# Hot embedding rows picked by two planes over groups of 4 or 5 rows, the row chosen by a mask

### What does this kernel compute?

```python
B, S, F, D, K = 2048, 16, 39, 16, 16
# rows of the tables: 12500, 1250, 1250, 125000, 1000, 1250, 12500, 1000,
#                     12500, 125000, 1000, 12500, 1250, 1000, 125000, 1000
e = jnp.stack([tbl_0[ids[:, 0]], ..., tbl_15[ids[:, 15]]], axis=1)      # (B, 16, 16)
# interaction of x0 = e (16 fields) and xl = r_x0 (39 fields):
A = jnp.repeat(e, 39, axis=1)
Bm = jnp.repeat(r_x0, 16, axis=2).reshape(B, 16 * 39, D)
z = jnp.einsum("bnh,bnd,nk,khd,kd->bkh", A, Bm, alpha, w, hv[..., 0])
h = jnp.concatenate([z.reshape(B, -1), dense_ctx], axis=1)
h = jnp.maximum(h @ W_top1 + b_top1, 0.0)     # 512
h = jnp.maximum(h @ W_top2 + b_top2, 0.0)     # 256
y = h @ W_top3                                # 1
```

### Which lines change?

The 8 or 10 places of a hot table are split in two groups of 4 or 5 (`G = 2`). The ids are divided by 4 or 5 on VectorE, so that a plane marks the group, not the place; a half needs two planes instead of ten. TensorE multiplies each plane with all places of the group at once (64 or 80 columns), once for each of the three bf16 parts, and adds parts and groups up in PSUM. What comes out holds 4 or 5 candidate rows for each id; VectorE multiplies them with a mask of the place within the group, made at the start for all halves, and adds up over the places. The picks of a half go in three fills of 512 columns, alternating between the two banks. All eight halves pick nine fields. ScalarE no longer subtracts the partition's offset from the ids; `make_plane` does it as the first of two operations. The remainders of both packs of tables are formed on VectorE, not by TensorE with a negated identity.

```diff
-NPLANE = 9
+G = 2
+GROUP = {f: KT[f] // G for f in HOT}
+KINDS = [[1, 2, 5, 12], [4, 7, 10, 13, 15]]
+PLACES = [GROUP[fs[0]] for fs in KINDS]
...
+        parts = sb("parts", [TP, 3, KT_ALL, D], bf16)
+        onehot = sb("onehot", [TP, 2, G, len(HOT), HB], bf16)
...
+            def make_plane(n, g, pack=None):
...
+                nc.vector.tensor_scalar(onehot[:, n % 2, g, lo:hi, :], ids_b[0:TP, n % 2, lo:hi, :],
+                                        row_of[0:TP, 0:1], float(g), ALU.subtract, ALU.is_equal).then_inc(hot_made, 1)
+            def keep_rows(i):
+                n, tiles, kinds = FILLS[i]
...
+                        made = nc.vector.tensor_tensor(masked[:, i % 2, cols].rearrange("p (f m d) -> p f m d", m=m, d=D),
+                                                       o_bank[i % 2][:, cols].rearrange("p (f m d) -> p f m d", m=m, d=D), on, ALU.mult)
+                made.then_inc(rows_masked, 1)
+                dve.wait_ge(rows_masked, i + 1)
...
                         made = nc.vector.tensor_reduce(dst, src, AX.X, ALU.add)
                 made.then_inc(rows_kept, 1)
+            def group_ids(at, lo, hi):
+                nc.vector.tensor_scalar(ids_q[:, lo:hi], ids_hot[:, lo:hi], inverse[:], -0.45, ALU.mult, ALU.add).then_inc(ids_scaled, 1)
+                dve.wait_ge(ids_scaled, at + 1)
+                nc.vector.tensor_scalar(ids_half[:, lo:hi], ids_q[:, lo:hi], ROUND, -ROUND, ALU.add, ALU.add).then_inc(ids_cast, 1)
...
+            for g in range(G):
+                make_plane(0, g, 0)
+            split_off(0, 0)
+            make_mask(0, 0, 2)
+            split_off(0, 1)
+            for g in range(G):
+                make_plane(0, g, 1)
...
+            keep_rows(0)
+            keep_rows(1)
+            for n in range(2):
+                split_off(1, n)
+            make_mask(1, 2, NT)
...
-            def take_row_off(n):
-                act.wait_ge(in_ids_b[n], 16)
...
+            def pick_rows(i):
+                n, tiles, kinds = FILLS[i]
...
+                if i >= 2:
+                    pe.wait_ge(rows_masked, i - 1)
+                at, first = 0, True
+                for kind, cut in enumerate(kinds):
+                    m, fs = PLACES[kind], KINDS[kind][cut]
+                    for tile in tiles:
+                        for f in fs:
+                            for g in range(G):
+                                for part in range(3):
+                                    made = nc.tensor.matmul(o_bank[i % 2][:, at:at + m * D], onehot[:, n % 2, g, HOT.index(f), tile * P:(tile + 1) * P],
+                                                            parts[:, part, KT_AT[f] + g * m:KT_AT[f] + (g + 1) * m, :], start=first,
+                                                            stop=g == G - 1 and part == 2, skip_group_check=True)
+                                    first = False
+                            at += m * D
+                made.then_inc(rows_picked, 1)
-            def rest_sums(n):
-                    for ks, left in TABLES_LEFT:
-                        nc.tensor.matmul(left, ident[0:TP, 0:TP], table[:, ks, :], start=True, stop=False, skip_group_check=True)
-                for ks, left in TABLES_LEFT:
-                    made = nc.tensor.matmul(left, neg_ident[:], parts[:, ks, n, :], start=False, stop=True, skip_group_check=True)
```

More of the change, by code:

```diff
@@ L36, with runs @@
 PACK_K = [sum(KT[f] for f in pack) for pack in PACKS]
[L38 to L58, removed]
+G = 2
+GROUP = {f: KT[f] // G for f in HOT}
+KINDS = [[1, 2, 5, 12], [4, 7, 10, 13, 15]]
+PLACES = [GROUP[fs[0]] for fs in KINDS]
+OF_KIND = slice(HOT.index(KINDS[0][0]), HOT.index(KINDS[0][-1]) + 1)
+assert HOT[OF_KIND] == KINDS[0] and all(GROUP[f] == PLACES[kind] for kind in range(2) for f in KINDS[kind])
+MASK_AT = [0, len(KINDS[0]) * PLACES[0]]
+N_MASK = MASK_AT[1] + len(KINDS[1]) * PLACES[1]
+N_PLACES = max(PLACES)
+SIZES = [(0, len(HOT), -G), (0, len(HOT), -1)]
+ROUND = float(3 << 22)
+def runs(fs):
+    found, at = [], 0
+    while at < len(fs):
+        end = at + 1
+        while end < len(fs) and (end == at + 1 or fs[end] - fs[end - 1] == fs[at + 1] - fs[at]):
+            end += 1
+        found.append((at, end - at, fs[at + 1] - fs[at] if end > at + 1 else 1))
+        at = end
+    return found
+FILLS = []
+FIRST_FILLS = {}
+for _n in range(8):
+    _fills = ([((_t,), (slice(0, 3), slice(0, 1))) for _t in range(2)] + [((_t,), (slice(3, 4), slice(1, 5))) for _t in range(2)]
+              if _n == 0 else
+              [((_t,), (slice(0, 4), slice(1, 4))) for _t in range(2)] + [((0, 1), (slice(0, 0), slice(0, 5, 4)))])
+    FIRST_FILLS[_n] = len(FILLS)
+    FILLS += [(_n, *fill) for fill in _fills]
+FIRST_FILLS[8] = len(FILLS)
 UH = FT
@@ L78 @@
 NPROD = 4
-NPLANE = 9
 Y_TILES, QT = 4, 32
-GATHERED = [[[f for f in fs if f not in HOT[:end_hot(n)]] for fs in ([0, 1, 2, 3, 4, 5, 6], [13, 14, 15], [7, 8, 9, 10, 11, 12])] for n in range(NH)]
+GATHERED = [[[f for f in fs if f not in HOT] for fs in ([0, 1, 2, 3, 4, 5, 6], [13, 14, 15], [7, 8, 9, 10, 11, 12])] for n in range(NH)]
 FILL_PACK = [max([p for p, pack in enumerate(PACKS[:2]) for f in pack if f < top]) for top in (7, 16, 16)]
@@ L116, with planes_by @@
 BEFORE = -1
[L118 to L124, removed]
-for _n in range(1, NH):
[L126 to L135, removed]
+PLANE_STEPS = {1: [1, 1], 2: [4, 5], 3: [7, 8], **{n: [UH * (n - 1) - 4, UH * (n - 1) - 3] for n in range(4, NH)}}
+PICK_STEPS = {1: [2, 2, 3], 2: [6, 7, 7], 3: [9, 10, 11], **{n: [UH * (n - 1) - 2, UH * (n - 1) - 1, UH * (n - 1)] for n in range(4, NH)}}
+KEEP_STEPS = {1: [2, 3, 3], 2: [7, 8, 8], 3: [10, 11, 12], **{n: [UH * (n - 1) - 1, UH * (n - 1), UH * (n - 1) + 1] for n in range(4, NH)}}
+PLANES, PICKS, KEEPS = {}, {}, {}
+for _n in range(1, NH):
+    for _g in range(G):
+        PLANES.setdefault(PLANE_STEPS[_n][_g], []).append((_n, _g))
+    for _i in range(3):
+        PICKS.setdefault(PICK_STEPS[_n][_i], []).append(FIRST_FILLS[_n] + _i)
+        KEEPS.setdefault(KEEP_STEPS[_n][_i], []).append(FIRST_FILLS[_n] + _i)
+def planes_by(n):
+    return G * (n + 2)
 def kept_at(n, p):
-    return p + 1 if n == 0 else n + 2
+    return 2 * p + 2 if n == 0 else FIRST_FILLS[n + 1]
 PE_IDS = 4
@@ L213, in program @@
         id8 = sb("id8", [len(HOT), len(HOT)], fp32)
+        of_kind = sb("of_kind", [len(HOT), 1], fp32)
+        inverse = sb("inverse", [len(HOT), 1], fp32)
+        places = sb("places", [P, N_PLACES], fp32)
+        ids_q = sb("ids_q", [len(HOT), B], fp32)
+        id_q = sb("id_q", [P, NT, len(HOT)], fp32)
+        id_r = sb("id_r", [P, NT, len(HOT)], fp32)
+        mask = sb("mask", [P, NT, N_MASK], fp32)
+        masked = sb("masked", [P, 2, 512], fp32)
         alpha_r = sb("alpha_r", [P, 2, FT, K], fp32)
@@ L239, in program @@
         assert at_win + n_win <= NPROD * HP * HB
[L240 removed]
+        rests = [[prod[0:TP, 1, n * PACK_K[0] * D:(n + 1) * PACK_K[0] * D].rearrange("p (k d) -> p k d", d=D) for n in range(2)],
+                 [spare[0:TP, at_win + n_win + n * PACK_K[1] * D:at_win + n_win + (n + 1) * PACK_K[1] * D].rearrange("p (k d) -> p k d", d=D) for n in range(2)]]
+        assert at_win + n_win + 2 * PACK_K[1] * D <= NPROD * HP * HB
         zeros = sb("zeros", [P, 512], bf16)
[L242 removed]
         tower = sb("tower", [P, 10 * HB], fp32)
@@ L426, in _ @@
         def _(dve):
[L427 to L445, removed]
+            def make_plane(n, g, pack=None):
+                lo, hi = (0, len(HOT)) if pack is None else (N_FIRST * pack, N_FIRST if pack == 0 else len(HOT))
+                if g == 0 and n >= PE_IDS:
+                    dve.wait_ge(in_ids_b[n], 16)
+                elif g == 0:
+                    dve.wait_ge(t_emptied, FIRST_JOBS if pack == 0 else last_ids(n) + 1)
+                if g == 0 and n >= 2:
+                    dve.wait_ge(rows_picked, FIRST_FILLS[n - 1])
+                nc.vector.tensor_scalar(onehot[:, n % 2, g, lo:hi, :], ids_b[0:TP, n % 2, lo:hi, :],
+                                        row_of[0:TP, 0:1], float(g), ALU.subtract, ALU.is_equal).then_inc(hot_made, 1)
@@ new lines, in keep_rows @@
+            def keep_rows(i):
+                n, tiles, kinds = FILLS[i]
+                lo, nt = 2 * n + tiles[0], len(tiles)
+                dve.wait_ge(rows_picked, i + 1)
+                if i in (0, FIRST_FILLS[1]):
+                    dve.wait_ge(mask_made, 1 if i == 0 else 2)
+                if i >= 2:
+                    dve.wait_ge(rows_kept, i - 1)
+                at = 0
+                for kind, cut in enumerate(kinds):
+                    m, fs = PLACES[kind], KINDS[kind][cut]
+                    if len(fs) == 0:
+                        continue
+                    step = cut.step or 1
+                    size = len(fs) * m * D
+                    for tile in range(nt):
+                        cols = slice(at * nt + tile * size, at * nt + (tile + 1) * size)
```

(116 more changed lines are left out.)

61 lines of the change are left out of this document (22 added, 39 removed).

### What does the profiler show before the change?

One profiled execution on the slowest core, in us unless ns is written; L12 is line 12 of the kernel. 1 busy time (PEld: TensorE's weight loads), 2 busy tenths in 40 slices (PEclk: granted clock), 3 DMA queues, 4 the chain that ended last, 5 costly groups with the idle time before them and its releaser, 6 DMA issues.

```text
span 193.9 us, 6045 instructions
## 1 busy us (share of the span) xinstructions
PE 178.2 (92%) x2630; PEld 136.3 (70%) x2630; DVE 153.2 (79%) x173; ACT 76.0 (39%) x212; POOL 119.6 (62%) x120
## 2 busy tenths in 40 slices
PE   6469697899599998999999999999999999999994
PEld 2258585486469867796878778877887696686682
DVE  3568933956969999999999999999999878868000
ACT  3285609502643216347143715443340252350232
POOL 1877877841835787777777777777777777500000
PEclk9999969579889999999999999999999999999999
DMA  4986946921969997597469576848672760000000
GB/s 72 344 252 95 257 166 219 118 79 20 229 184 406 240 395 216 120 326 247 110 169 348 174 189 161 328 130 214 209 254 49 183 223 10 7 0 3 0 0 0
DMA packets 14578, 32.70 MB, mean 169 GB/s; under 512 B 6499, under 2 KB 10448, under 8 KB 11472
## 3 DMA queue, kind: packets, MB, share of 16 engines
q1 hardware_dynamic: 9717, 29.95, 51.0%
q0 software_dynamic: 3712, 0.96, 5.0%
q10 hardware_dynamic: 1124, 1.43, 2.3%
HBM read 32.28 MB, written 0.05 MB: 167 GB/s over the span
## 4 chain that ended last, share of the span: by engine, by line
PE 72%; ACT 2%; issue 1%; DVE 0%
PE bank L773 18%; PE bank L700 15%; PE bank L706 14%; PE bank L728 12%; PE bank L761 5%; PE bank L693 4%; PE bank L714 1%; PE bank L752 1%; PE bank L686 0%; ACT tower L546 0%; ACT ids_b L540 0%; ACT e_cols L569 0%; ACT tower L548 0%; DVE e L446 0%; ACT y_rows L552 0%
## 5 line engine op out<-in xcount | busy, mean ns | idle before, releaser
L420 POOL DMA_INDIRECT e<-tbl_dram,ids_all x116 | 119.4, 1029 | 48.4 <-issue 33.2
L509 DVE TENSOR_TENSOR prod<-x,bank 128x2048 f32<-128x2048 f32 x40 | 91.0, 2277 | 10.9 <-issue 7.2
L437 DVE TENSOR_SCALAR onehot<-ids_b 125x2304 bf16<-125x2304 f16 (+5 forms) x90 | 52.2, 627 | 1.5 <-ACT ids_b L540 1.0
L728 PEld LDWEIGHTS bank<-parts,onehot 125*128 125x128 bf16 x1248 | 36.6, 98 | 7.7 <-issue 3.3
L773 PE MATMUL bank<-prod,m_w 128*32 128x256 f32 x640 | 41.0, 395 | 0.1
L728 PE MATMUL bank<-parts,onehot 125*128 125x48 bf16 x1248 | 38.1, 187 | 2.1 <-ACT parts L597 1.6
L700 PE MATMUL bank<-tower,w_z 128*128 128x256 f32 x128 | 31.4, 390 | 0.0
L706 PE MATMUL bank<-tower,w 128*128 128x256 f32 x128 | 30.5, 381 | 0.1
L773 PEld LDWEIGHTS bank<-prod,m_w 128*32 128x32 f32 x640 | 19.5, 113 | 14.1 <-issue 4.1
L700 PEld LDWEIGHTS bank<-tower,w_z 128*128 128x128 f32 x128 | 23.1, 190 | 5.2 <-ACT tower L602 2.3
L706 PEld LDWEIGHTS bank<-tower,w 128*128 128x128 f32 x128 | 23.3, 192 | 3.4 <-ACT tower L546 0.5
(11 more groups left out here) (47 smaller groups left out, 67.0 us busy)
## 6 DMA issues: line engine op xcount, KB each, us to landing
x<-x_dram SPq DMA_DIRECT2D x16, 1024.0 KB
x<-x_dram SPq DMA_DIRECT2D x16, 512.0 KB
ids_b<-ids_half_dram SPq DMA_DIRECT2D x4, 576.0 KB, 6.7
e<-tbl_dram,ids_all POOLq DMA_INDIRECT x116, 3.5
prod<-windows_c_dram ACTq DMA_DIRECT2D x1, 768.0 KB, 6.5
prod<-windows_c_dram ACTq DMA_DIRECT2D x1, 512.0 KB, 4.6
w_z<-w_z_dram SPq DMA_DIRECT2D x1, 512.0 KB, 7.8
w<-w_dram SPq DMA_DIRECT2D x1, 512.0 KB, 7.1
```

The lines of the kernel that those rows point to most:

```text
L420: nc.gpsimd.indirect_dma_start(out=e[:, tile, f * D:(f + 1) * D], out_offset=None, in_=t[f"tbl_{f}"][:, :], in_offset=bass.IndirectOffsetO ...
L437: nc.vector.tensor_scalar(onehot[:, at % NPLANE, lo:hi, :], ids_b[0:TP, n % 2, lo:hi, :], float(k), None, ALU.is_equal).then_inc(hot_made, 1)
L509: nc.vector.tensor_tensor(prod[:, s % NPROD, :].rearrange("p (q b) -> p q b", q=HP), x0[:, tile % NX, :].rearrange("p (q b) -> p q b", q=H ...
L728: made = nc.tensor.matmul(out, onehot[:, PLANE_AT[n, lo, k] % NPLANE, j, bt * P:(bt + 1) * P], parts[:, KT_AT[f] + k, :, :], start=k == 0 ...
```

### What were the times without the change?

| | before |
|---|---|
| median time | 197.43 us (3 runs, 196.82 to 200.9) |
| profiled execution: own time / span | 196.52 us / 193.9 us |
| PE busy / weight loads busy | 178.2 us (92%) / 136.3 us |
| DVE busy | 153.2 us (79%) |
| ACT busy | 76.0 us (39%) |
| POOL busy | 119.6 us (62%) |
| mean granted TensorE clock | 0.965 |
| share of PE in the chain that ended last | 72% |

### What happened to the run time?

Faster: a run takes 2.8% less time than it did.

The kernel after takes 192.43 us (median of 10 runs, 190.28 to 195.32), the kernel before beside it 197.55 us (10 runs, 195.29 to 202.29). The ratio is 0.972, with a 95% interval of 0.966 to 0.978: faster, by about 5.5 us. The profiled execution took 192.11 us, with a span of 190.1 us, 3.8 us under the span before. The ratio is taken from the undisturbed executions alone, so it need not be the quotient of the medians.

What follows compares the result with a forecast made beforehand. The prediction took TensorE's chain of waits to bound the kernel from 50 us on. Savings of 3.9 us in steady halves and 0.5 us at the start gave 197.4 - 4.4 = 193.0, stated as 193.2 us, range 189.0 to 197.5.

Steps and rivals of the forecast that it cites:

- Its terms: Whole kernel: 3.9 us from six steady halves and 0.5 us from the first part, 4.4 us in all.
- TensorE's chain sets the time, and VectorE and GpSimd don't: From 50 us on: waits run through TensorE alone, 18.43 us a half; VectorE nearly full, GpSimd's gathers 17.7 us.
- The allowance of 0.2 us for new waits between picking and masking: Between TensorE's picking and VectorE's masking: new waits raise the forecast from 193.0 to 193.2 us.
- a steady half saves the middle of 0 and 1.3 us, 0.65 us: TensorE's picking: 1.3 us saved if matmuls stay at 25.0 ns, nothing if time follows columns; the middle, 0.65 us, taken.
- six halves save this, 3.9 us, and the last nothing: TensorE's picking: 0.65 us in each of six steady halves, 3.9 us; the last, now with nine hot fields, gains nothing.
- the start gives 0.5 us: First part: TensorE's remainder pass goes, VectorE takes it plus masks and a second id pass; net gain 0.5 us.
- VectorE gets at least 2.4 us looser in a half: VectorE per half: fewer planes save over 4.5 us, masking and reductions take 3.7 against 1.65 us; at least 2.4 us looser.
- the plane operation could lose its fast rate (208 us): VectorE's planes, rival: 2.56 us each at the product's rate, halves 20.2 us, total about 208 us; slower given 0.14.
- GpSimd's 17.7 us in a half caps the gain: GpSimd's 14 gathers, 17.7 us a half, lie just under TensorE's new 17.8 us and cap a larger gain.

### Why was the prediction right, and where its sum was off?

The main cause of the gain is TensorE's shorter picking of hot rows. From 50 us on in the kernel before, and from 76 us on in the kernel after, TensorE is the engine that everything waits for; a half of 256 rows was 18.43 us of its work. The change replaces 160 short matmuls by 108 longer ones with the same 7,680 columns; picking falls from about 4.1 to 3.58 us and the half to 17.89 us. Giving TensorE the missing 0.53 us back, as 21 matmuls on zeros in a half of the new kernel, brought the half back to 18.43 us and took back 3.4 of the 5.5 us (ratio to before 0.989 against 0.972). Taking 21 of the 160 matmuls out of the old kernel, with nothing else changed, brought its half to 17.91 us and the time down by 1.7% or 3.3 us (interval 0.4% to 3%). The two agree in their middles; the interval of each reaches over 1 us to either side. The forecast of 193.2 us was 0.8 us off the measured 192.43, and that is in part luck. Its terms add up to 4.4 us; in the one pair of profiles they measure 0.84 us at the start and 2.9 us behind it, 3.75 together, and the ratio over ten executions says 5.5.

**That TensorE's chain sets the time, and VectorE and GpSimd don't.** Right for the steady halves, with less room than was thought. Counted from start to start, VectorE's work of a half is 17.2 us in the new kernel, against 17.89 us of TensorE's; in the old one it was 18.1 against 18.43. With three masked products made twice in each half of the new kernel, VectorE's work became 18.0 us and the halves grew to 17.89, 18.01 and 18.08 us, with TensorE waiting for a product in the longer ones; the times of that run scattered too much for a ratio. So VectorE's relief made nothing faster by itself in these halves, but without it VectorE, not TensorE, would have set them once its lead was used up. From 56 to 76 us the step fails: there TensorE idled 1.04 us behind VectorE's late masked sums. The allowance of 0.2 us for new waits between picking and masking was made for this and was too small for it.

**That a steady half saves the middle of 0 and 1.3 us, 0.65 us.** The mechanism is right and the size nearly: 0.55 us. The middle was taken between two bounds without a reason, so the size is luck. What lies behind it is a floor. A matmul of 48 columns took 25.0 ns; cut to 32 columns it takes 24.7 to 24.8 ns; at 64 columns it takes 29.2 and at 80 columns 36.0 ns. The last two differ by 6.8 ns for 16 columns, 0.43 ns each, which is about one cycle at 2.4 GHz, where the rows put the clock (granted 1.00). In cycles the old matmuls paid 60 for 48 columns, while 64 and 80 columns cost 70 and 86: the columns are the same in all, but the old form paid for some twelve cycles more than its columns and the new ones for six. The Trainium skill, "TensorE: Matmul & The Clock Gate", section "Weight-path perf modes — Fast Weight Load (FWL) and DoubleRow", gives 128/4 = 32 cycles in theory for a fast load of fp8 weights, reads bf16 two elements at a time, and puts the measured gain at about twofold. By twofold on 128 cycles, an estimate from the page, a load takes 64 cycles or 26.7 ns. The floor measured here, 24.7 to 25.0 ns, is a little under it, but no run shows that the weight load makes the floor.

**That six halves save this, 3.9 us, and the last nothing.** The step that was mis-sized: the trace shows 2.9 us from 56 us to the end. The half in which the old kernel's last rows were picked had only seven fields to pick, and came out at 17.84 us before and 17.88 after; the two stretches that hold the last picks gave 0.36 us together. Two extra fields cost the old kernel 0.80 us in its stretches when tried alone, so the change also took on that much. In the first stretches the gain comes in another size than 0.65 each. Between the first two milestones the old kernel makes 250 picking matmuls and the new one 150, and that stretch brought 1.68 us; in the next one it is 178 against 150, at the longer pitch, and 0.39 us went back.

**That the start gives 0.5 us.** Too low if anything. In the pair of profiles the kernel after is 0.84 us ahead at 56 us. Moving the second pack's table remainders to VectorE alone, in the old kernel, gave 0.85 us, with an interval from 0.04 to 1.7 us. Together with the 3.3 to 3.4 us of picking that is 4.2 of 5.5 us; the remaining 1.3 us lies within the intervals and was not assigned. What the masks, the second pass over the ids and ScalarE's lighter work (76.0 to 63.4 us busy) did to the start was not tried alone. The profile with the remainders moved doesn't show where its gain is: the first contraction came 2.3 us earlier, but at the first milestone that lead was gone, above all to a pause of TensorE of 2.56 us.

**That VectorE gets at least 2.4 us looser in a half.** Wrong by more than half: 1.15 us in durations, 0.9 us from start to start (18.1 to 17.2 us). The masks and reductions were put at 3.7 us by the old reduction's rate for 384 elements. They take 5.4 us, for two reasons that count about the same. There are thirteen small instructions in place of three, and each has a fixed part of about 0.14 us (masked products: 280 ns for 128 elements, 482 ns for 320). And the new reductions are slower by element: 250 ns for 64 and 582 ns for 256 is 1.73 ns an element, where the old ones, 349 ns for 192 and 551 ns for 384, took 1.05. The old ones read PSUM and the new ones groups of four or five from SBUF; no run separates the two. In the steady halves it did no harm, since VectorE was off the chain.

**That the plane operation could lose its fast rate (208 us).** It didn't: 2,304 elements with a per-partition subtrahend and two operations took 836 ns in one steady half, against 754 to 756 ns of the old form, so a tenth more (the 752 ns of the page is a mean with smaller planes in it); at the products' rate it would have been 2.56 us. The Trainium skill, "VectorE: DVE Perf Modes", section "What auto-detection actually checks", says that the tensors' types, steps and places decide and names no scalar among them; the trace agrees.

**That GpSimd's 17.7 us in a half caps the gain.** Not borne out: with the picking cut to 32 columns a half took 17.26 us with its 14 gathers. A gather took 985 ns in the mean of the new kernel, 1,029 before.

### What carries over to other kernels?

Short bf16 matmuls with a new stationary operand each have a floor of 25 ns here, at 32 as at 48 columns; at such widths several can be merged into one wider matmul, if the engine that must then throw most of the result away has room for it. Busy share doesn't tell who sets the pace: VectorE was 98% busy and more in most halves, and TensorE set it. Compare instead the work of one round on each engine, from start to start and not by adding durations up, which overlap: 18.1 against 18.43 us before, 17.2 against 17.89 after. The second-largest of these is also where the gain stops when only the largest is made shorter. The saving of a part has to be summed over the stretches that hold it, not multiplied by the number of halves; schedules pick ahead, so the first and last stretches differ.

### What did the runs show of the hardware?

TensorE paused where no semaphore held it, in the middle of unbroken sequences: 0.72 us between two window turns with 21 matmuls left out, 2.56 us among ten filler transposes with the remainders moved, 0.82 us between the 32nd and 33rd of 36 picks with nine fields in the last half. Two more stand in the kernel before, 0.52 us at 76.06 and 0.54 us of its weight loads at 69.0. A packet of q8, a queue that carries instructions, comes one to three microseconds ahead of the end of each. For the kernel with fewer matmuls, whose pause ended at 126.75, the DMA view of 124.0 to 126.8 us (both packets lie between 124 and 125):

```profile
q8 instruction: 1, 0.02, 2.2%
q14 instruction: 1, 0.01, 0.7%
```

The page of the kernel after has 18 packets of q8 in all where before has 20, so most of them come without a pause. It may be that TensorE waited for its own code, and that a program with fewer instructions (5,323 against 6,045) would pause less; no run isolated this, so it is argued and not shown.

TensorE's granted clock fell to 1.2 GHz in parts of the first 56 us, and where it fell cost part of what the kernel after was ahead. The stretch from 50 to 55 us, first of the kernel before, then of the kernel after (the granted clock stands third from the end):

```profile
50.00:55.00 5.00, 4.55 (x32) 3.45 (x32) 3.78 (x6) 1.75 (x5) 4.08 (x4) 0.66 0.97 237
```

```profile
50.00:55.00 5.00, 5.00 (x33) 3.53 (x29) 0.73 (x1) 0.18 (x1) 1.64 (x2) 0.50 0.63 163
```

In both kernels TensorE had waited before the clock fell, 2.4 and 3.9 us for ScalarE's ids. ScalarE's copy of the embeddings just ahead started at 48.97 us in the kernel before and at 47.20 us in the kernel after, 1.77 us earlier; at the first milestone it was 0.84 us ahead. In between, the contraction of one unit, sixteen matmuls, took 1.16 us in the kernel before and 1.87 us in the kernel after, so the clock accounts for 0.71 us there, in a stretch that lost 0.93 us in all.
